# A per-image 3x3 convolution from five shared products in place of six, with its helpers on GpSimd, SyncE and ScalarE

### Which function is being tuned?

```python
# x: (8, 32, 64, 64) f32
def L0(x, weight, fc_w, fc_b):            # spectral convolution
    x_ft = rfftn(x)                       # over (h, w)
    blk = einsum('bimn,iomn->bomn', x_ft[:, :, :32, :32], weight)
    return einsum('bchw,oc->bohw', irfftn(blk padded with zeros), fc_w) + fc_b

def L1(x, dft_weight, ksm_w, bias, scale):    # one kernel per image
    att = softmax(sigmoid(x.mean((2, 3)) @ ksm_w.T))         # over 16 kernels
    kernels = clip(ifft2(einsum('bk,koihw->boihw', att, dft_weight)).real, -10, 10)
    return (conv3x3(x, kernels[b], padding=1) + bias) * scale

x = x + L0(gn(x), ...)                    # gn: normalised over (h, w) per channel
x = x + L1(gn(x), ...)
```

### What does the change do?

The weights of every image become five sets (`k` = 0..4): the three tap columns w0, w1, w2 and the differences w0-w1 and w2-w1. With P the padded row, output column 2q is w1*S + w0*P[2q] + (w2-w1)*P[2q+2] and column 2q+1 is w1*S + (w0-w1)*P[2q+1] + w2*P[2q+3], where S[q] = P[2q+1] + P[2q+2]. `conv(b, 0)` computes the common product with S, `conv(b, 1)` and `conv(b, 2)` the two products of even and of odd columns, each over all 16 row blocks and 32 columns (512 in all).

S is computed by GpSimd into `sa` (two images per instruction), its shifted copies `sb_of` by SyncE, sixteen DMAs of 128 KB that stand between the copies of `xb`. ScalarE evicts the common bank with the bias to `shared`; VectorE adds it to the even and the odd bank, writing every second column of the output buffer. There are four output buffers; six banks serve the convolution, two images at a time. The pads move to ScalarE, with two more for S. The last product of the last image is cut in two, and ScalarE issues half of its stores. The order of calls on each engine is changed.

```diff
-        conv_w = [sb(f"conv_w{r}", B * 3 * 32) for r in range(2)]
+        conv_w = [sb(f"conv_w{r}", B * 5 * 32) for r in range(2)]
...
-        ost = bd_buf[:, 0:2048].rearrange("p (s n) -> p s n", s=2)
+        ost = bd_buf[:].rearrange("p (s n) -> p s n", s=4)
...
+        def conv_bank(b, n):
+            half, bank = divmod((3 * b + n) % 6, 2)
+            return slot[slot_of["i2", 5 + half]][:, 512 * bank:512 * bank + 512]
+        def store(eng, b, j, us):
+            eng.dma_start(out[b].rearrange("c (u j) w -> j c u w", j=4)[j, :, us],
+                          ost[32 * j:32 * j + 32, b % 4].rearrange("c (u w) -> c u w", w=W)[:, us]
+                          ).then_inc(stored[b % 4], 16)
 # SyncE, behind the two xb copies of the n-th image
+                if n in (3, 5, 7):
+                    for i in ((0, 2, 1, 3) if n == 3 else (4, 6) if n == 5 else (5, 7)):
+                        sp.wait_ge(s_ready, 2 * (i // 4) + i % 2 + 1)
+                        sp.dma_start(sb_of[i // 4][0:64, i % 4, 1:UB + 1], sa[64:128, i]).then_inc(sb_in[i], 16)
+                        sp.dma_start(sb_of[i // 4][64:128, i % 4, 0:UB], sa[0:64, i]).then_inc(sb_in[i], 16)
             for b in range(B):
...
+                    sp.wait_ge(out_dve, 2 * b + 2 + n)
+                    for j in range(4 // parts):
+                        store(sp, b, j, slice(UB // parts * n, UB // parts * (n + 1)))
 # GpSimd, last
+            for g in range(2):
+                for k in range(2):
+                    gp.wait_ge(xa_ready, 8 * g + (4 * k + 4 if g else 8))
+                    bs = slice(4 * g + k, 4 * g + k + 3, 2)
+                    nc.gpsimd.tensor_tensor(sa[:, bs], xa[:, bs, :, 1:W + 1:2], xa[:, bs, :, 2:W + 2:2],
+                                            ALU.add).then_inc(s_ready, 1)
 # ScalarE
+            def pads(g):
...
+                for dst, value, scale in ((xa[:, bs, :, 0:WP:WP - 1], bcast(mean, UB, 2), 1.0),
+                                          (xb[:, bs, :, 0:WP:WP - 1], bcast(mean, UB + 1, 2), 1.0),
+                                          (xb[0:64, bs, 0, 1:W + 1], bcast(mean[0:64], W), 1.0),
+                                          (xb[64:128, bs, UB, 1:W + 1], bcast(mean[64:128], W), 1.0),
+                                          (sb_of[g][0:64, :, 0], bcast(mean[0:64], 32), 2.0),
+                                          (sb_of[g][64:128, :, UB], bcast(mean[64:128], 32), 2.0)):
+                    act.activation(dst, value, ACT.Copy, scale=scale).then_inc(pads_ready, 1)
...
             def out_copy(b):
-                act.wait_ge(conv_done, 2 * b + 1)
+                act.wait_ge(conv_done, 3 * b + 1)
...
+                    act.wait_ge(out_dve, 2 * b - 2)
+                act.activation(shared[:, b % 2], conv_bank(b, 0), ACT.Identity,
                                bias=g2["btot"][:, b // 4, b % 4:b % 4 + 1]).then_inc(out_act, 1)
 # its order from here, images in brackets
+  finish_stats(0) softmax(0) pads(0) squares(4, 4) squares(5, 5) weights(0, [0]) squares(6, 6) weights(0, [1])
+  squares(7, 7) out_copy(0) finish_stats(1) weights(0, [2, 3]) softmax(1) out_copy(1) pads(1) out_copy(2)
+  weights(1, [0, 1]) out_copy(3) weights(1, [2, 3]) out_copy(4..7), half of the last image's stores
 # VectorE, kernels(g)
+                nc.vector.tensor_tensor(sets[:, 3:5], sets[:, 0:3:2], sets[:, 1:2].broadcast_to([128, 2, 3, 32]),
+                                        ALU.subtract).then_inc(kern_ready, 1)
...
             def out_copy(b):
...
+                v.wait_ge(out_act, b + 1)
+                if b >= 4:
+                    v.wait_ge(stored[b % 4], 64)
...
+                        v.wait_ge(conv_done, 3 * b + 2 + y + n)
+                        nc.vector.tensor_tensor(rows[:, us, :, y], own[:, us], common[:, us], ALU.add).then_inc(out_dve, 1)
 # its order from here
+  attention(0) add_x(4) add_x(5) kernels(0) weights(0, [0]) kernel_sums(0) add_x(6) add_x(7) weights(0, [1])
+  bias_total(0) row_sums(1) weights(0, [2, 3]) variance(1) out_copy(0) pooled(1) scales(1) sigmoid(1) by_group(1)
+  attention(1) out_copy(1) out_copy(2) kernels(1) weights(1, [0]) kernel_sums(1) weights(1, [1]) out_copy(3)
+  bias_total(1) weights(1, [2, 3]) out_copy(4..7)
 # TensorE, conv(b, n, rows)
+                    pe.wait_ge(s_ready, 2 * g + i % 2 + 1)
+                    pe.wait_ge(sb_in[b], 32)
...
+                terms = (((1, None),), ((0, 0), (4, 2)), ((3, 1), (2, 3)))[n]
+                for k, col in terms:
+                    for j, (r, shifted, u) in enumerate(((1, True, 0), (0, False, 0), (1, False, 0), (0, True, 1))):
+                        if col is None:
+                            src = sb_of[g][:, i, u + u0:u + u1] if shifted else sa[:, b, u0:u1]
+                        else:
+                            src = (xb if shifted else xa)[:, b, u + u0:u + u1, col:col + W - 1:2]
+                        last = pe.matmul(ps[32 * j:32 * j + 32, 32 * u0:32 * u1], cw[r][:, b, k, :], src,
+                                         start=(k == terms[0][0]), stop=(k == terms[-1][0]))
 # its order from here
+  conv(0, 0) conv(0, 1) mean_through_kernels(0) conv(0, 2) conv(1, 0) sum_rows(1) conv(1, 1) conv(1, 2)
+  logits(1) conv(2, 0) conv(2, 1) spread(1) conv(2, 2) aggregate(1) conv(3, 0..2) mean_through_kernels(1)
+  conv(4..7, 0..2), the last product of image 7 in two halves of rows
```

More of the change, by code:

```diff
@@ L525, in _ @@
             softmax(0)
+            pads(0)
             squares(4, 4)
[L527 removed]
             squares(5, 5)
+            weights(0, 0)
             squares(6, 6)
+            weights(0, 1)
             squares(7, 7)
+            out_copy(0)
             finish_stats(1)
[L532 removed]
+            weights(0, 2, 3)
             softmax(1)
             out_copy(1)
[L535 to L536 removed]
+            pads(1)
+            out_copy(2)
+            weights(1, 0, 1)
+            out_copy(3)
+            weights(1, 2, 3)
+            for b in range(4, B):
                 out_copy(b)
+            for n in range(2):
+                act.wait_ge(out_dve, 2 * B + n)
+                for j in (2, 3):
+                    store(act, B - 1, j, slice(UB // 2 * n, UB // 2 * (n + 1)))
         @block.vector
@@ L799, in _ @@
             out_copy(1)
+            out_copy(2)
             kernels(1)
-            out_copy(2)
+            weights(1, 0)
+            kernel_sums(1)
+            weights(1, 1)
+            out_copy(3)
             bias_total(1)
-            for b in range(3, B):
+            weights(1, 2, 3)
+            for b in range(4, B):
                 out_copy(b)
@@ L902, in i1, with i2 @@
                 last.then_inc(i1_done, 1)
-            def i2(k, bank):
-                ps = take_slot(pe, ("i2", k)) if bank == 0 else slot[slot_of["i2", k]]
+            def i2(k, bank, *part):
+                ps = slot[slot_of["i2", k]]
+                if bank == 0 and part in ((), (2,)):
+                    take_slot(pe, ("i2", k))
                 g, x, u0 = k // 4, (k // 2) % 2, 8 * (k % 2)
-                for u in range(4 * bank, 4 * bank + 4):
+                for u in range(4 * bank, 4 * bank + 4)[slice(*part or (None,))]:
                     h = 4 * (u0 + u)
@@ L947, in mean_through_kernels, with conv @@
                 for j in range(4):
-                    last = pe.matmul(small[32 * j:32 * j + 32, 160:164], kern[:, 864:896], g2["mdiag"][:, g],
+                    last = pe.matmul(small[32 * j:32 * j + 32, 160:164], kern[:, 1056:1088], g2["mdiag"][:, g],
                                      start=True, stop=True)
                 last.then_inc(bias_done, 1)
-            def conv(b, half):
-                if half == 0:
-                    g = b // 4
-                    if b % 4 == 0:
+            def conv(b, n, rows=slice(0, UB)):
+                g, i = divmod(b, 4)
+                u0, u1 = rows.start, rows.stop
+                if n == 0:
+                    if i == 0:
@@ L963, in conv @@
-                ps = slot[slot_of["conv", b]]
-                u0 = 8 * half
-                for kw in range(3):
-                    for j, (r, src, u) in enumerate(((1, xb, u0), (0, xa, u0), (1, xa, u0), (0, xb, u0 + 1))):
-                        last = pe.matmul(ps[32 * j:32 * j + 32, 512 * half:512 * half + 512], cw[r][:, b, kw, :],
-                                         src[:, b, u:u + 8, kw:kw + W], start=(kw == 0), stop=(kw == 2))
+                if b < 2:
+                    pe.wait_ge(xa_ready, 2 * (6 + (3 * b + n) // 2))
+                elif n == 0:
+                    pe.wait_ge(out_act, b - 1)
+                else:
+                    pe.wait_ge(out_dve, 2 * (b - 2) + n)
```

143 lines of the change are left out of this document (76 added, 67 removed).

### What does the profiler show before the change?

The page is one execution under the profiler, slowest core; times in us unless marked ns, Lnnn a source line. Parts: engine busy times, 40 slices in busy tenths (PEclk is TensorE's granted clock), DMA queues, the critical chain, the costliest instruction groups (busy, mean ns, idle before and its releaser), DMA issues.

```text
span 143.4 us, 4809 instructions
## 1 busy us (share of the span) xinstructions
PE 127.2 (89%) x2076; PEld 93.4 (65%) x2076; DVE 79.5 (55%) x198; ACT 65.4 (46%) x130; POOL 44.3 (31%) x40
## 2 busy tenths in 40 slices
PE   0889997999998679799999799997999999999970
PEld 0889996899997569799999698832225222323310
DVE  0088777799879326433586569894843832210220
ACT  0684765568982136233178713499610751011010
POOL 7990000039899999999000000000000000000000
PEclk9999999999999999999999999999999999999999
DMA  4999997999300466888827995593988018364384
GB/s 100 274 264 220 224 260 223 371 406 396 135 7 5 95 146 138 193 196 183 193 50 167 178 169 72 114 175 68 179 153 192 7 35 177 81 148 90 76 178 98
DMA packets 70612, 23.07 MB, mean 161 GB/s; under 512 B 67648, under 2 KB 67904, under 8 KB 70592
## 3 DMA queue, kind: packets, MB, share of 16 engines
q1 hardware_dynamic: 70592, 22.78, 68.9%
HBM read 14.38 MB, written 4.19 MB: 130 GB/s over the span
## 4 chain that ended last, share of the span: by engine, by line
PE 73%; DVE 9%; ACT 6%; issue 6%; DMA 2%; SPq 1%; DVEq 0%; ACTq 0%
PE slot L967 22%; PE slot L897 10%; PE slot L818 9%; PE slot L910 7%; PE slot L877 6%; PE slot L840 5%; PE slot L886 5%; DMA x_buf<-x 2%; ACT conv_w L506 2%; ACT q_buf L483 2%; DVE y_buf L652 2%; PE slot L844 2%; DVE conv_w L739 2%; PE aggp L940 2%; PE aggp L840 1%
## 5 line engine op out<-in xcount | busy, mean ns | idle before, releaser
L967 PE MATMUL slot<-w_buf,conv_w 128*32 128x512 f32 x192 | 42.3, 593 | 0.0
L967 PE MATMUL slot<-y_buf,conv_w 128*32 128x512 f32 x192 | 42.2, 593 | 0.0
L967 PEld LDWEIGHTS slot<-w_buf,conv_w 128*32 128x32 f32 x192 | 12.1, 109 | 22.4 <-issue 22.2
L818 PE MATMUL slot<-cst,x_buf 128*64 128x64 f32 x512 | 18.3, 234 | 5.6 <-DMA x_buf<-x 4.1
L818 PEld LDWEIGHTS slot<-cst,x_buf 128*64 128x64 f32 x512 | 17.6, 149 | 6.0 <-issue 5.9
L763 DVE TENSOR_SCALAR bd_buf<-slot,st 128x512 f32<-128x512 f32 x8 | 6.0, 751 | 19.9 <-PE slot L967 19.9
L910 PE MATMUL slot<-cst,t_buf 128*128 128x128 f32 x128 | 15.5, 278 | 0.8 <-issue 0.8
L910 PEld LDWEIGHTS slot<-cst,t_buf 128*128 128x128 f32 x128 | 14.7, 192 | 1.4 <-issue 1.2
L897 PE MATMUL slot<-cst,r_buf 128*64 128x128 f32 x256 | 14.6, 274 | 0.7 <-ACT r_buf L468 0.7
L897 PEld LDWEIGHTS slot<-cst,r_buf 128*64 128x64 f32 x256 | 13.9, 137 | 1.0 <-ACT r_buf L468 0.9
L559 DVE TENSOR_REDUCE row_sq<-q_buf 128x16 f32<-128x1024 f32 (+1 forms) x9 | 9.8, 1095 | 7.8 <-ACT q_buf L438 7.7
(11 more groups left out here) (117 smaller groups left out, 188.1 us busy)
## 6 DMA issues: line engine op xcount, KB each, us to landing
x_buf<-x SPq DMA_DIRECT2D x16, 256.0 KB, 4.4
w_buf<-w_modes SPq DMA_DIRECT2D x16, 256.0 KB, 5.1
x_buf<-x SPq DMA_DIRECT2D x32, 128.0 KB, 3.1
w_buf<-y_buf SPq DMA_DIRECT2D x16, 256.0 KB, 5.7
out<-bd_buf SPq DMA_DIRECT2D x28, 128.0 KB, 2.8
t_buf<-dft_w SPq DMA_DIRECT2D x4, 288.0 KB, 6.3
out<-bd_buf SPq DMA_DIRECT2D x8, 64.0 KB, 1.9
cst<-consts SPq DMA_DIRECT2D x1, 388.0 KB, 5.4
```

Source lines behind the costliest of these rows:

```text
L818: last = pe.matmul(ps[64 * ri:64 * ri + 64, col:col + 64], x_part(k)[:, i, q, :], const("fwd_h")[:, 64 * ri:64 * ri + 64], start=True, sto ...
L967: last = pe.matmul(ps[32 * j:32 * j + 32, 512 * half:512 * half + 512], cw[r][:, b, kw, :], src[:, b, u:u + 8, kw:kw + W], start=(kw == 0) ...
```

### What were the times without the change?

| | us |
|---|---|
| median of 3 runs (144.9 to 145.69) | 145.47 |
| profiled execution | 145.16 |
| its span | 143.4 |
| PE busy, DVE, ACT, POOL | 127.2, 79.5, 65.4, 44.3 |
| L967 (convolution) matmuls, busy | 42.3 + 42.2 |

### What was predicted before the run?

TensorE matmul columns bound the stretch: 92.65 start + 34.4 products + 3.8 small matmuls = 130.85; 0.5 for no margin and 4.5 tail give 135.85; plus 1.76 is 137.6, given as 137.8 us for the median, range 135.8 to 142.5.

### Faster or slower?

Change in run time: -3.7%.

The changed kernel takes 140.04 us, median of four runs (139.67 to 140.62), against 145.38 before (144.9 to 145.69): ratio 0.963, 95% interval 0.958 to 0.968, so 5.3 us faster. The forecast was 137.8 with a range of 135.8 to 142.5: right in direction and range, 2.2 us too low. The profiled execution took 140.62.

A forecast was written before the change was run, and what follows sets the result against it.

The forecast's parts named there:

- Bound and products: Stretch after the second inverse transform: bounded by matmul columns; five products of 0.859 us replace six per image, saving 6.9 us.
- an overhead per instruction fits both ... so I take 1.0: Moving operands with a step of two: L877's and L818's excess is per-instruction overhead, hidden at 512 columns, so no cost.
- the 0.5 for the places without margin: Waits in group 1's chain, at the numerators and kernels(1), where PE would arrive just in time: 0.5 us allowed.
- upper bound (1.34 by L877): Step-two products could cost 1.34 times, as the mode mixing with runs of two elements: 9.3 us on 32 products.
- rival C: Step-two moving operand takes two fetches per column, 27.5 us more on 32 products, 165 us in all; chance 0.08.
- Rival A: GpSimd's sums hold up VectorE instructions with two SBUF inputs for a whole sum: 4.4 us, 142.2 in all; chance 0.09.
- Start: Kernels ready at 91.4, first weights by 92.45, before PE's i2 matmuls end at 92.6; convolution starts at 92.65.
- Interleaving: Weight copies spread between ScalarE's squares: the 0.94 us gap ahead of the statistics matmul goes; later margins are nil.
- rival B: Second group's chain becomes the bound if step-two output doubles VectorE's sums to 1.34: 2.0 us, 139.8; chance 0.11.
- S copies: SyncE's shifted copies of S stay hidden: image 0's land by 91, 1.6 us before use; last issue about 104.5.
- rival D: The change doesn't start early because S copies land after 92.6: 3 us on PE, 140.8; chance 0.04.
- Tail: Last matmul to end of span: 4.5 us as before, no gain, with bounds 4.0 and 5.5.

The follow-up runs named there:

- contig_2: Changed kernel, but the 32 products with a step of two read 32 neighbouring columns (second measurement): 138.34 us, ratio 0.949, against 139.92 for the changed kernel beside it.
- probe_steps: Changed kernel, but ten products of images 4 to 7 read rows of neighbouring columns or single runs with steps 1 to 16: 145.01 us, one run.
- one_input: Changed kernel, but GpSimd's third sum became a one-input multiplication (2 x P[2q+1]) of the same size: 139.59 us, one run.
- sum_late: Changed kernel, but GpSimd's third sum waits for kernels(0): 140.28 us first, 139.06 when repeated beside the changed kernel's 139.92.
- b_inter: Kernel before the change, with only group 0's weight copies spread between additions and squares: 144.96 us, ratio 0.994, against 145.91 before.

### Why was the prediction right, and where not?

- *Bound and products.* Right: the stretch is matmul columns end to end, and five products replaced six. Wrong is the step "an overhead per instruction fits both ... so I take 1.0". Those products took 0.935 instead of 0.859 (1.09), 2.4 us over 32, more than the whole miss of 2.2 (the 0.5 for the places without margin and 0.2 of small matmuls came back). `contig_2` wins 1.5 to 1.6 of it; the other 0.8 to 0.9 is what its odd columns cost even as neighbours, without a known cause. In one long run the step costs 1.05 (`probe_steps`). The cost lay inside my upper bound (1.34 by L877), and rival C named the mechanism; but I weighed C as a double fetch, with 0.08, instead of moving the forecast some way to the bound. The contiguous L818 explained most of L877's excess, not that all of the step was free.
- *Rival A.* I took L625's undisturbed run as a refutation. It was one kind of pair only. A two-input GpSimd sum does hold up a VectorE instruction with two SBUF inputs until about its end, as the Trainium skill (SBUF — State Buffer, Who interferes with whom) says of GpSimd instructions that read SBUF; `one_input` shows that a one-input one, which reads SBUF too, did not. The price was 0.45 us, not the 4.4 that I worked out, for three reasons in the rows: the sums took 1.92, not 2.7, L718's delay was over before VectorE's next t copy was due, and the weight copies beside the fourth sum were not held (0.99 for three, as elsewhere).
- *Start.* 10.86 instead of 10.20 from the mark. 0.46 of it is L775, since `sum_late` has 10.40. The other 0.20: in both traces the first product starts 0.3 us behind the end of ScalarE's third weight copy (93.91 to 94.22 after, 94.20 to 94.52 in `sum_late`), where I left 0.2, and without L775 that copy ends 0.1 later than forecast. The equal distance points to the weights as what sets the start, not the i2 matmuls as I had it; no run moved the weights alone.
- *Interleaving and rival B.* The 0.94 gap went, as `b_inter` shows alone. None of the places "without margin" cost anything: since PE needed 4.63 us per image, the kernel sums (115.51) were there 0.6 us ahead of PE (116.09). The 0.5 allowed for them was not used. VectorE's sums with output step two took 0.68 each (10.2 us for the 15 whole ones), the lower bound.
- *S copies, rival D.* Right that they hide, though later than forecast: SyncE's timeline after shows the first issue at 85.01 and the last at 108.52, not 104.5, as copies of 128 KB behind copies of 256 KB took up to 1.7 us to issue.

```profile
85.01 1.21 SPq L348 DMA_DIRECT2D t_buf<-x_buf  x1
...
108.52 0.60 SPq L349 DMA_DIRECT2D r_buf<-x_buf  x1
```

- *Tail.* 4.15 against 4.5, inside its bounds, but in other parts: SyncE's last store starts 1.0 us behind the last matmul instead of 1.6, and the span ends 3.2 behind that instead of 2.4.
- *Sum.* The profiled forecast was 137.6; the place of the mark, which differs from execution to execution, +0.9, start +0.7, convolution +1.7, tail -0.35 and 0.1 around the span give 140.6.

### What carries over to other kernels?

Before a transformation that saves matmul columns by reading every n-th element, price the step: for f32 here 2 cost 1.05 to 1.09, 3 cost 1.6, 4 and more about 2.1. A saving of a sixth survives a step of 2 and no larger one. Work on an idle engine is not free: look at which instructions of its neighbour it holds up, and move it by one wait. When a nearby row bounds an unknown cost at 1.34 and another explains most of it away, take something between, not the lower end. And when executions differ by more than a change is worth, compare them from a fixed point behind the stretch that differs.

### What did the runs show of the hardware that was not expected?

The step curve of a moving f32 operand, four column groups at once: 0.43, 0.45, 0.68, 0.90 us per pass of 512 columns at steps 1, 2, 3 and 4, and no more than 0.94 up to 16. GpSimd's two-input sum of 1024 elements took 1.92 us, its one-input multiplication of the same size 2.93, and only the former held up VectorE. Weight copies of 32x160 on VectorE were not held up by either (0.99 us for three). Rows of 32 neighbouring columns cost 0.43 us a pass from an even column and 0.45 from an odd one.
